# Another order of VectorE's first operations, and half of a row's x asked for by another queue, in a gated graph kernel

## The edit

Three things change. The transfer of row 0's second half of x leaves SyncE's list, where it was second, and becomes the first instruction of ScalarE's program, ahead of the layer's bias. VectorE's program keeps all its operations, in another order between row 1's first statistics and row 1's second split. And `center` and `center_rest` no longer wait on the semaphores that VectorE itself raises.

```diff
             load_x(0, 0)
-            load_x(0, 1)
             for k in range(T):
                 load_adj(k)
...
+            act.dma_start(xs[0][:, half(1), :], x[0, 1]).then_inc(x_loaded[0][1], 16)
             act.dma_start(bias_row[0:SQUARE + 1:SQUARE, :], l0_bias.partition_broadcast(2)).then_inc(bias_row_loaded, 16)
...
             def center(k, t):
-                dve.wait_ge(var_ready, J * k + t // HALF + 1)
...
             def center_rest(k, t):
-                dve.wait_ge(xn_ready, T * k + t + 1)
                 dve.wait_ge(nat_hi_ready, T * k + t + 1)
...
             norm_stats(1, 0)
             norm_var(1, 0)
             norm_eps(1, 0)
-            norm_stats(1, 1)
             split_mixed(0, 0)
             center(1, 0)
             center(1, 1)
             split_mixed(0, 1)
+            norm_stats(1, 1)
             norm_var(1, 1)
             norm_eps(1, 1)
             center_rest(1, 0)
             center_rest(1, 1)
             center(1, 2)
             center(1, 3)
             residual(0, 0)
+            center_rest(1, 2)
+            center_rest(1, 3)
             norm_stats(2, 0)
-            center_rest(1, 2)
+            residual(0, 1)
             norm_var(2, 0)
-            residual(0, 1)
             norm_eps(2, 0)
-            center_rest(1, 3)
             norm_stats(2, 1)
+            split_mixed(1, 0)
+            norm_shift(2, 0)
             norm_var(2, 1)
             norm_eps(2, 1)
-            norm_shift(2, 0)
-            split_mixed(1, 0)
             norm_row(2, 0)
             norm_row(2, 1)
             norm_shift(2, 1)
+            split_mixed(1, 1)
             norm_row(2, 2)
             norm_row(2, 3)
-            split_mixed(1, 1)
             norm_rest(2, 0)
             norm_rest(2, 1)
             residual(1, 0)
```

## The computation

```python
h = jnp.maximum(_layernorm(x), 0.0)
x = x + (adj @ h @ weight + bias)                 # first layer
h = jnp.maximum(_layernorm(x), 0.0)
for _ in range(3):                                # second layer, gated
    a = adj @ h                                   # av = concat([a, a])
    z = sigmoid(av @ w3.T + b3 + h @ u3.T + bu3)
    r = sigmoid(av @ w4.T + b4 + h @ u3.T + bu3)
    hv = tanh(av @ w5.T + b5 + (r * h) @ u5.T + bu5)
    h = (1.0 - z) * h + z * hv
out = x + h                                       # x: 16 x 512 x 256, adj: 512 x 512
```

## Baseline

| | before |
|---|---|
| time, median of 2 runs | 149.03 us (148.96 to 149.11) |
| time of the profiled execution | 149.32 us |
| span of its slowest core, core 3 | 147.8 us |
| spans of the 8 cores | 146.5 to 147.8 us |
| TensorE busy (matmul) | 139.9 us, 95% |
| VectorE busy | 107.3 us, 73% |
| ScalarE busy | 76.7 us, 52% |
| GpSimd busy | 23.8 us, 16% |
| chain that ended last: TensorE, DMA, VectorE | 84%, 6%, 2% |

### Its profile

How to read it: one execution, slowest core, us unless ns; L and a number is a source line. 1 busy time by engine, 2 the same in 40 slices (tenths; PEclk the granted TensorE clock), 3 DMA queues, 4 the chain that set the end, 5 groups by cost and what they waited for, 6 DMA issues and landing times.

```text
span 147.8 us, 2550 instructions; the slowest of 8 cores (146.5 to 147.8 us)
## 1 busy us (share of the span) xinstructions
PE 139.9 (95%) x665; PEld 117.0 (79%) x665; DVE 107.3 (73%) x228; ACT 76.7 (52%) x140; POOL 23.8 (16%) x41
## 2 busy tenths in 40 slices
PE   4899799999999999999999999999999999999990
PEld 4667688888888888888888888888888888888980
DVE  1786999879796896877758959179492694463893
ACT  4385235566996532864347634458344493132740
POOL 2313319338100032000400003100023000000000
PEclk9999999999999999999999999999999999999997
DMA  3889403700400002120121200211003110030004
GB/s 119 146 278 317 139 4 28 116 0 0 71 7 0 0 16 82 53 56 11 33 76 53 56 4 23 79 47 51 18 5 89 53 49 22 0 142 2 0 4 142
DMA packets 8850, 8.83 MB, mean 60 GB/s; under 512 B 2050, under 2 KB 6148, under 8 KB 8836
## 3 DMA queue, kind: packets, MB, share of 16 engines
q1 hardware_dynamic: 7888, 7.35, 16.9%
q0 software_dynamic: 944, 1.31, 5.1%
q10 hardware_dynamic: 4, 0.00, 0.0%
HBM read 4.46 MB, written 1.05 MB: 37 GB/s over the span
## 4 chain that ended last, share of the span: by engine, by line
PE 84%; DMA 6%; DVE 2%; issue 2%; SPq 2%; DVEq 0%; ACT 0%; ACTq 0%
PE ps_a L332 22%; PE ps_z L341 8%; PE ps_z L342 8%; PE ps_z L343 8%; PE ps_v L342 7%; PE ps_v L341 7%; PE ps_v L343 7%; DMA xs<-x 6%; PE ps_r L332 4%; PE ps_r L342 4%; PE ps_r L341 4%; PE ps_r L343 4%; PE ps_v L356 2%; SPq L205 1%; PE ps_z L356 1%
## 5 line engine op out<-in xcount | busy, mean ns | idle before, releaser
L312 POOL DMA_DIRECT2D staging<-staging x16 | 7.9, 507 | 66.5 <-DVE staging L784 66.5
L574 ACT ACTIVATE a_hi<-ps_a 128x512 fp32r<-128x512 f32 x14 | 8.3, 596 | 17.2 <-PE ps_a L332 17.1
L332 PE MATMUL ps_a<-adj_hi,nat_hi 128*128 128x512 f32 x56 | 15.6, 392 | 0.2
L748 DVE TENSOR_TENSOR a_lo<-ps_a,a_hi 128x512 fp32r<-128x512 f32 x14 | 9.5, 688 | 8.6 <-ACT a_hi L574 8.6
L332 PE MATMUL ps_a<-adj_lo,nat_hi 128*128 128x512 f32 x56 | 15.4, 391 | 0.0
L332 PE MATMUL ps_a<-adj_hi,nat_lo 128*128 128x512 f32 x56 | 15.3, 389 | 0.0
L810 DVE TENSOR_TENSOR r<-ps_r,hu 128x512 f32<-128x512 f32 x12 | 8.2, 691 | 9.3 <-PE ps_r L343 9.3
L606 ACT ACTIVATE r<-r,gate_bias 128x512 f32<-128x512 f32 x12 | 8.4, 724 | 11.8 <-DVE r L810 11.8
L834 DVE TENSOR_TENSOR v<-v,z 128x512 f32<-128x512 f32 x10 | 6.9, 695 | 9.4 <-ACT v L638 9.4
L332 PEld LDWEIGHTS ps_a<-adj_hi,nat_hi 128*128 128x128 f32 x56 | 10.3, 188 | 2.8 <-issue 0.8
L332 PEld LDWEIGHTS ps_a<-adj_hi,nat_lo 128*128 128x128 f32 x56 | 10.5, 188 | 2.2
(11 more groups left out here) (117 smaller groups left out, 334.5 us busy)
## 6 DMA issues: line engine op xcount, KB each, us to landing
staging<-staging SPq DMA_DIRECT2D x48, 32.0 KB, 1.9
xs<-x SPq DMA_DIRECT2D x4, 256.0 KB, 5.9
staging<-adj_t SPq DMA_DIRECT2D x4, 256.0 KB, 6.7
outs<-xs SPq DMA_DIRECT2D x32, 32.0 KB, 1.9
w_sum<-gate_weights SPq DMA_DIRECT2D x3, 256.0 KB, 9.6
w_sum<-gate_weights POOLq DMA_DIRECT2D x3, 256.0 KB, 4.4
w_sum<-u_weights SPq DMA_DIRECT2D x2, 256.0 KB, 9.4
staging<-staging POOLq DMA_DIRECT2D x16, 32.0 KB, 1.8
```

The costliest lines, as they stand in the source:

```text
L312: pool.dma_start(landed_square(e, (e + 2) % G), state_square(e, (e + 2) % G)).then_inc(opposite_moved[c], 16)
L332: return pe.matmul(mix_bank[q][j][:], rows[s][:, k, tile(j)], columns[:, k, :], start=start, stop=stop, skip_group_check=True)
L574: act.activation(to, sums, ACT.Copy).then_inc(a_hi_ready, 1)
L748: dve.tensor_tensor(to, sums, high.bitcast(F32), ALU.subtract).then_inc(a_lo_ready, 1)
```

## Forecast, written ahead of the run

Once both rows of x are normalized, TensorE alone was taken to carry the chain. Gains of 0.67 + 0.21 + 0.2 = 1.1 us, less 0.2 given back, left 0.9: 148.1 us, range 147.3 to 149.1.

## Measured

Run time went up by 1.8%.

The kernel became slower: 152.13 us (151.12 to 152.9, 11 runs) against 149.2 us before (148.96 to 150.41, 10 runs). The ratio is 1.0184, 95% interval 1.0155 to 1.0213. The profiled execution took 151.12 us, the quickest of the eleven, so its trace shows 1.8 us of the 2.9.

What follows compares the result with a forecast made beforehand.

Steps and rivals of the forecast that it cites:

- the queues' term: SyncE issues everything behind x 0.43 us earlier; taking the DMA piece as transfer-limited, half an issue counted, 0.2 us gained.
- The opposite case: At the start, shared DMA engines land x's first half and bias 1.5 us later, row 1's x late too: 149.9 us.
- The bias, counted at nothing: Bias lands later behind 256 KB, delaying ScalarE's first piece; ScalarE idles 1.79 us before its first nat_hi, so no loss.
- the split's 0.67 us: Row 1's first a_lo split starts at 15.05 instead of 15.72 us, taking 0.67 off TensorE's wait of 1.02 us.
- the gap's 0.21: center_rest(1, 3), moved ahead of row 2's statistics, should close the weight load's gap in ps_r: 0.21 us gained.
- The 0.2 us set aside for giving back: Part of the gain comes back as VectorE's splits of row 1 meet TensorE earlier: 0.2 us, an estimate.

## Looking back

### Why the prediction was wrong

The prediction was 148.1 us, 0.9 faster; the kernel took 152.1, 2.9 slower. The main cause of the measured outcome is that x's second half, asked for by a second queue at the same moment as the first, shares the DMA engines with it: in the traced execution the first half of x is late on half of the cores (statistics from 6.5 to 7.2 us instead of 3.8 to 4.7), and the bias behind the second half comes at 5.1 to 7.0 us instead of 3.8 to 4.3. With the queue change alone the kernel took 151.45 us against 148.94; with the order alone it took 148.65. With row 0's halves left with SyncE and another 256 KB, row 1's first half, put on ScalarE's queue it lost the same, 151.67 against 148.68 us.

**The step that failed: the queues' term, "I take it as limited by transfer and count half an issue", 0.2 us of gain.** The forecast saw that the bytes are the same and concluded that moving one request to another queue could only bring the rest forward. But one queue is also an order. With one queue, the first half had 0.36 MB moved in the microsecond from 3 to 4 us for itself and what follows it; with two, 0.15 MB on its queue and 0.17 on the other. The total up to 12 us is nearly the same, 205 GB/s on core 7 against 202; what changed is what arrives first. All that the kernel does at the start hangs on that half. In place of 0.2 us of gain the queues cost 2.5, and no core gained: even the four that came through in the trace of after begin their first mix at 8.7 to 8.9 us, where the eight of before begin it at 7.8 to 8.3.

**The opposite case was named and priced too low.** The prediction gave, as the strongest way to a slower kernel, that the shared DMA engines bring the first half and the bias 1.5 us late, and 149.9 us. On the slowest core they were late by 3.0 and 2.8 us. And the metric takes the slowest of eight: in the profiled execution four cores came through undisturbed, with spans of 146.7 to 146.9 us, and counted for nothing.

**The bias, counted at nothing because ScalarE idles 1.79 us before its first nat_hi, failed too.** That idle time lies behind GpSimd, which does the bias's low part before the reciprocal deviation that nat_hi waits for. The reserve was GpSimd's, and small. On core 3 before:

```profile
5.63 0.73 POOL L267 TENSOR_TENSOR rstd<-vareps,minus_half 128x2 f32<-128x2 f32 x1 [0.48 <-DVE vareps L705]
```

With the bias moved behind x on SyncE's queue, 0.27 us passes there although vareps has long been ready, so the reserve is nearer to 0.2 us. In that run, without a second stream, ScalarE took the bias at 4.3 to 5.4 us and the kernel took 149.6 us against 148.94, and part of that belongs to transfers asked for later. A later bias can cost more: with the queue changed alone, a core that had its first half on time but its bias at 6.01 us left TensorE waiting 2.02 us, and its span was 148.6 us. On the slowest core of the changed kernel x came last, by 0.50 us, and the bias was nearly as late; how the loss divides between them is not shown for the kernel as a whole.

**The order: the split's 0.67 us was about right, the gap's 0.21 was not.** With the order alone, TensorE's wait for the first low part was gone on seven of the eight cores; before, it was 1.02 us on core 3 and 0.65 on core 7. The gap lay in the weight loads, while TensorE's products ran on. Row 1's mix takes 5.55 us with it (core 3 before) and 5.52 without (core 7 after), so the term was worth 0.03 us. The 0.2 us set aside for giving back measured 0.23 to 0.25. There VectorE's norm_shift(2, 1), moved ahead of row 1's second split, waits 0.35 us for GpSimd's inverse deviation. GpSimd isn't held up by its own transfer issue, as it starts 0.16 us after vareps is ready; norm_shift simply stands too close behind vareps. From these rows some 0.4 us is left, an estimate. The order alone measured 0.3 us, ratio 0.9975 (0.9960 to 0.9989), against the 0.7 to 0.9 us that it was credited with. On the slowest core of that run VectorE waited 1.06 us for row 1's x, to 12.98 us, and TensorE still waits 0.34 us for a_lo.

In the whole change even this gain doesn't show: ratio 1.0184, against 1.0170 with the queue changed alone, in intervals that overlap. On a late core there is nothing to gain. With the old order and the queue changed, the slowest core's low part starts 1.99 us behind the projection's first product, without a wait for a_lo, and after the whole change it is 1.99 us too.

**What nobody priced: TensorE's clock.** With the bias late, TensorE had nothing to do from 5.77 to 8.18 us on the slowest core after. The busy time of each engine in three stretches of that core, after (us, then busy us of TensorE, its weight loads, VectorE, ScalarE, GpSimd, then the granted clock, DMA share and GB/s):

```profile
5.00:8.00 3.00, 0.76 (x4) 0.36 (x2) 0.88 (x4) 0.83 (x2) 0.68 (x1) 1.00 0.87 244
8.00:10.00 2.00, 1.82 (x8) 1.43 (x8) 1.72 (x9) 0.60 (x2) 0.74 (x2) 0.81 1.03 282
10.00:12.00 2.00, 1.64 (x5) 1.14 (x5) 1.97 (x6) 2.00 (x5) 0.69 (x1) 0.50 0.86 284
```

and the same stretches of the same core before:

```profile
5.00:8.00 3.00, 3.00 (x12) 2.16 (x10) 2.68 (x13) 1.19 (x3) 1.62 (x3) 1.00 0.86 158
8.00:10.00 2.00, 2.00 (x10) 1.35 (x9) 1.54 (x4) 1.45 (x4) 0.08 (x1) 1.00 0.98 309
10.00:12.00 2.00, 2.00 (x10) 1.56 (x9) 1.82 (x5) 1.69 (x4) 0.00 (x0) 1.00 0.95 297
```

The clock is at 0.50, the 1.2 GHz level, from 10 to 12 us, just as the first mix begins, and its first pair of matrix products takes 1.19 us instead of 0.71. From the mix's first product to the projection's first it is 6.63 us. It was 5.96 on this core before, and it is 5.84 on core 3 after, where the slow products were nearly over when the mix began: 0.7 to 0.8 us for the clock, an estimate from these rows, not isolated by a run.

The late start carries the rest. On that core the mix starts 2.47 us later than before and takes 0.67 longer; the way on to the projection's low part is 0.80 shorter, most of it the 0.65 us of wait that is gone. Together the low part starts 2.34 us later, and the span is 2.3 us longer.

The clock can cost more than here. With row 1's first half on ScalarE's queue, the slowest core had its statistics at 6.35 us, earlier than the 6.64 of another core, whose span was 148.8 us. But its clock stood at 0.50 from 10 to 16 us, its mix took 8.08 us, and its own span was 151.0 us.

### What to carry to other kernels

A queue is also a priority. Two transfers of 256 KB asked for by two queues at once each went at about half the pace here (0.15 and 0.17 MB in a microsecond, against 0.36 on one queue alone); what is needed first should be alone in front, unless the issue time of the requests, 0.4 us here, is what is waited for. The Trainium skill, page "DMA: Bandwidth & Descriptors", section "Issuing engines are not separate DMA queues", says that requests from several engines only save the time to initiate them. In this case they saved 0.45 us of issue for adj and cost 2.5 us.

Idle time of an engine ahead of an instruction is a reserve only for what that engine waits on last; follow the late input through each engine on its way and take the smallest reserve.

On a kernel measured by its slowest core, a disturbance that strikes half of the cores costs its full size.

### What the runs showed of the hardware

DMA traffic has a lull between 4 and 7 us, before the change too: on core 7 it fell from 367 GB/s in the fourth microsecond to 45 GB/s in the sixth. A transfer that is done ahead of it (statistics at 3.7 to 4.9 us) is on time; one whose last packets fall into it ends at 6 to 7 us. That fits why cores come out either early or late, but it isn't shown. What makes the lull, and why it strikes some cores and not others, is open; no run here isolates it.

The queue with less left wasn't let through. On core 7 after, ScalarE's queue still had 17 of its 148 packets moved from 5 to 6 us and 11 from 6 to 7, beside 82 and 134 of SyncE's, most of those for data needed later.

One core can come late without the change, too. In 3 of the 25 executions of the kernel before that were timed beside the experiments, one core alone had a span of 150.1 to 150.6 us; no trace shows why.

The recorded clock doesn't show every slow stretch. On core 3 after, a pair of products took 1.19 us at 8.41 us and another 1.05 at 9.40, where the granted clock is given as 1.00; on core 7 pairs of 1.19 and 1.05 us go with 0.50. Why is open.
